# Another order of the attention loop on three engines, context copies on DVE, half-step sums, and an FFN mostly without Pool

**Profile.** The page is one execution under the profiler, slowest core; times in us unless marked ns, Lnnn a source line. Parts: engine busy times, 40 slices in busy tenths (PEclk is TensorE's granted clock), DMA queues, the critical chain, the costliest instruction groups (busy, mean ns, idle before and its releaser), DMA issues.

```text
span 648.3 us, 19271 instructions
## 1 busy us (share of the span) xinstructions
PE 609.1 (94%) x7561; PEld 417.6 (64%) x7561; DVE 551.2 (85%) x1027; ACT 526.2 (81%) x802; POOL 294.2 (45%) x436
## 2 busy tenths in 40 slices
PE   4999799999999999999999999999998999899998
PEld 3565466666666666666666666666665666889887
DVE  6997789998999899999998999899998998666832
ACT  3667699999999999999999999999999966342641
POOL 3586056228505721850573085247417565531521
PEclk9999999999999999999999999999999999899999
DMA  8988841440171145017113501721283233221021
GB/s 296 351 197 187 314 103 59 165 107 32 56 223 56 54 147 129 27 60 221 59 51 119 160 27 51 204 83 49 74 282 103 79 98 108 66 99 33 32 67 33
DMA packets 57796, 75.51 MB, mean 116 GB/s; under 512 B 5198, under 2 KB 49131, under 8 KB 55531
## 3 DMA queue, kind: packets, MB, share of 16 engines
q1 hardware_dynamic: 57706, 74.29, 38.0%
HBM read 51.13 MB, written 16.84 MB: 105 GB/s over the span
## 4 chain that ended last, share of the span: by engine, by line
PE 45%; DVE 24%; issue 7%; ACT 5%; POOL 4%; SPq 2%; DMA 1%; DVEq 0%; POOLq 0%; ACTq 0%
DVE prob L1174 18%; PE score L1429 10%; PE pv L1485 7%; PE trA L1485 6%; DVE probT L1154 3%; ACT prob L935 3%; PE pv L1468 3%; PE trA L1468 2%; PE score L1567 2%; PE trA L1591 1%; POOL gathered L780 1%; ACT probT L949 1%; PE trB L1591 1%; DMA cparts_scr<-cpart 1%; PE pv L1591 1%
## 5 line engine op out<-in xcount | busy, mean ns | idle before, releaser
L1174 DVE CUSTOM_DVE_ANT_0 prob<-score,mask 128x1024 f32<-128x1024 f32 x256 | 307.7, 1220 | 37.6 <-PE score L1429 34.4
L935 ACT ACTIVATE prob<-prob,minrow 128x2048 f32<-128x2048 f32 x128 | 256.5, 2004 | 7.6 <-POOL minrow L805 7.1
L1429 PE MATMUL score<-kst,qst 128*128 128x512 f32 x512 | 172.3, 437 | 10.7 <-DVE minhalf L1174 8.3
L805 POOL TENSOR_SCALAR minrow<-minhalf 128x1 f32<-128x1 f32 x128 | 37.3, 291 | 243.9 <-DVE minhalf L1174 242.7
L728 POOL TENSOR_SCALAR mask<-mask 128x256 f32<-128x256 int32 x112 | 120.9, 1080 | 9.0
L1429 PEld LDWEIGHTS score<-kst,qst 128*128 128x128 f32 x512 | 80.8, 187 | 56.2 <-DVE minhalf L1174 42.1
L1468 PEld LDWEIGHTS pv<-ident,prob 64*128 64x128 f32 x1024 | 72.9, 138 | 44.9 <-DVE probT L1154 15.8
L1468 PEld LDWEIGHTS trA<-ident,prob 64*128 64x128 f32 x1024 | 72.9, 138 | 40.5 <-DVE probT L1154 15.4
L1468 PE MATMUL pv<-ident,prob 64*128 64x64 f32 x1024 | 87.8, 226 | 8.5 <-ACT probT L949 5.1
L1468 PE MATMUL trA<-ident,prob 64*128 64x64 f32 x1024 | 87.9, 226 | 4.3 <-DVE probT L1154 1.1
L1468 PE MATMUL trB<-ident,prob 64*128 64x64 f32 x1024 | 88.9, 227 | 0.0
(11 more groups left out here) (162 smaller groups left out, 992.6 us busy)
## 6 DMA issues: line engine op xcount, KB each, us to landing
mask<-in_adj SPq DMA_DIRECT2D x8, 2048.0 KB, 9.3
cparts_scr<-cpart SPq DMA_DIRECT2D x64, 128.0 KB, 2.0
gathered<-cparts_scr SPq DMA_DIRECT2D x64, 128.0 KB, 2.8
qst<-parts_scr SPq DMA_DIRECT2D x28, 256.0 KB, 10.2
kst<-qst SPq DMA_DIRECT2D x48, 128.0 KB, 2.4
parts_scr<-mask SPq DMA_DIRECT2D x6, 512.0 KB, 5.9
ctx_scr<-gathered SPq DMA_DIRECT2D x16, 128.0 KB, 1.9
mask<-in_L_gnn_W SPq DMA_DIRECT2D x2, 1024.0 KB, 7.1
```

The lines of the kernel that those rows point to most:

```text
L805: pool.tensor_scalar(minrow[:, t % (MR // 2):t % (MR // 2) + 1], minhalf[:, 2 * t % MR:2 * t % MR + 1], minhalf[:, (2 * t + 1) % MR:(2 * t ...
L935: act.activation(a, a, ACT.Exp, bias=minrow[:, t % (MR // 2):t % (MR // 2) + 1], scale=-1.0, accum_out=denrow[:, p % 2, c, h:h + 1]).then_ ...
L1174: dve.tensor_tensor_reduce(out=prob[:, PLACE[t % PR], half * CH:(half + 1) * CH], in0=score[n % 2][:], in1=mask[:, p % 2, c, half * CH:(ha ...
L1429: mm = pe.matmul(score[n % 2][:, k * GT:(k + 1) * GT], qst[:, p % 2, h, c * P:(c + 1) * P], kst[:, h, at:at + GT], start=True, stop=True)
```

**Timings so far.**

| what | us |
|---|---|
| median of 3 runs | 649.24 (648.65 to 650.43) |
| profiled execution | 650.11, span 648.3 |
| busy in the span: PE, DVE, ACT, POOL | 609.1 (94%), 551.2 (85%), 526.2 (81%), 294.2 (45%) |
| busy in 65 us of the loop (280 to 345): PE, DVE, ACT, POOL | 62.44, 59.81, 62.38, 31.02 |
| busy in the 20 us from 540 to 560: PE, DVE, ACT, POOL | 17.26, 19.70, 11.79, 15.15 |
| one exp of 128x2048 on ACT, one ACT copy of 128x512, one ACT context copy of 128x256 | 2.004, 0.597, 0.382 |
| granted TensorE clock, whole span | 0.997 |

**Reference program.**

```python
h = relu(_layernorm(x))
hs, ht = layer_norm(h), layer_norm(h_target)      # ln1, masked by nodemask
q = (ht @ Wq + bq).reshape(T, 8, 32) / sqrt(32)
k = (hs @ Wk + bk).reshape(S, 8, 32)
v = (hs @ Wv + bv).reshape(S, 8, 32)
logits = where(adj != 0, einsum('thd,shd->hts', q, k), -1e30)
ctx = einsum('hts,shd->thd', softmax(logits), v).reshape(T, 256)
ht = layer_norm(ht + ctx @ Wo + bo)               # ln2
out = x + ht + gelu(ht @ W1) @ W2                 # W1: 256x1024, W2: 1024x256
```

**Change tried.** In the loop, DVE takes the context copy that ACT made. The pieces are in another order: PE issues the first two scores, then turns 0 and 1, the third score, the context product, the fourth score, and turns 2 and 3; DVE alternates minima and copies and ends with the copy of turn 2. At the end of the loop the output projection of group 0 goes ahead of the last head's turns, and all of that head's remaining copies are on ACT. The normalisation of the third group of contexts moves from the loop's end into the FFN, on Pool. The norm-2 transposes work on half partitions, and Pool's pieces of the FFN (two of eight `gelu_low` and `add_x` of each group) go to DVE. Pool adds the gathered parts two half steps earlier in a head group (`GATHER_AT`).

```diff
 SCALAR_FULLS = (1, 2, 5, 6, 7)
 PV_LAG = 2
-GATHER_AT = 6
+GATHER_AT = 4
 SUM_LAG = 2 * HG + GATHER_AT
 DEN_STEP = 3
...
             "p (c n) -> p c n", c=DC)
         cins = [cin0[:], cin1[:], cin2[:], cin_rest]
-        rsps.append(probT[:, :, :, :].rearrange("p b s t -> p (b s t)")[:, DC * GT:2 * DC * GT].rearrange(
-            "p (c n) -> p c n", c=DC))
+        rsps += [probT[:, :, :, :].rearrange("p b s t -> p (b s t)")[:, k * DC * GT:(k + 1) * DC * GT].rearrange(
+            "p (c n) -> p c n", c=DC) for k in (2, 1)]
         m1 = mask[:, 1, :, :].rearrange("p a n -> p (a n)")
         s2_bc, b2_bc, bo_bc = (rows2[:, k, :] for k in range(3))
         hid = m1[:, 1024:2048].rearrange("p (b d) -> p b d", d=D)
         xres = m1[:, 3072:4096].rearrange("p (b d) -> p b d", d=D)
-        ht2 = vals[:, 0:2 * GB, :]
+        ht2 = prob[:, 2, :].rearrange("p (b d) -> p b d", d=D)
...
             store_reciprocals(i, 0)
             store_part(i, H + 4)
-            sp.wait_ge(s_cn, NORM_PIECES)
-            spread_reciprocals(2)
             store_part(i, H + 5)
             store_sum(i, DC)
...
             sp.dma_start(xres, rows(x, 0)).then_inc(s_xr, 16)
             load_target(1)
+
+            sp.wait_ge(s_pv, NPAIR * H - 1)
+            spread_reciprocals(2)
             store_part(TRIPS, -2)
             store_part(TRIPS, -1)
             gather(TRIPS, -1)
             store_reciprocals(TRIPS - 1, 1)
+            load_target(2)
             store_sum(TRIPS, -1)
             for r in range(2):
...
                     sp.wait_ge(s_out, 16 * g)
                     sp.dma_start(xres, rows(x, g)).then_inc(s_xr, 16)
-                if g + 2 < NG:
+                if g == 1:
                     load_target(g + 2)
                 if g + 1 < NG:
...
                     if t % H == GATHER_AT and i * BCH // 2 + t >= SUM_LAG:
                         add_parts((i * BCH // 2 + t - SUM_LAG) // H)
-                    if fresh and 5 <= j < 5 + PIECES // 2:
+                    if fresh and j in CONVERT_AT:
                         load = 16 * (i + 2) if p == 1 else 16 * (i + 1)
-                        for k in (2 * (j - 5), 2 * (j - 5) + 1):
+                        for k in (2 * CONVERT_AT.index(j), 2 * CONVERT_AT.index(j) + 1):
                             convert(pp, k, (s_adj0, s_adj1)[pp], load)
                     if last and p == 1 and j >= SPLIT_FROM:
                         for n in range(SPLITS * (j - SPLIT_FROM), SPLITS * (j - SPLIT_FROM + 1)):
                             if n < 4 * WPIECES:
                                 split_weights(n // (2 * WPIECES), n // WPIECES % 2, n % WPIECES)
-                    if last and p == 1 and j >= NORM_FROM:
+                    if last and p == 1 and NORM_FROM <= j < NORM_FROM + 2:
                         normalise(j - NORM_FROM)
             body(0, False)
...
                 ins.then_inc(s_p3, 1)
                 pool.wait_ge(s_p3, step3[0])
-            def add_x(g):
-
-
-                pool.wait_ge(s_n3, GB * (g + 1))
-                pool.wait_ge(s_xr, 16 * (g + 1))
-                for j in range(GB):
-                    pool.tensor_tensor(xres[:, j, :], xres[:, j, :], ht2[:, g % 2 * GB + j, :], ALU.add).then_inc(s_xh, 1)
-
-            def gelu_low(g):
-
-                for f in POOL_LOW:
-                    pool.wait_ge(s_g, 2 * (FC * g + f + 1))
-                    pool.tensor_tensor(gell[:, f, :], gel[:, f, :], gelh[:, f, :].bitcast(F32),
-                                       ALU.subtract).then_inc(s_glp, 1)
-
             norm3(0)
-            add_parts(NPAIR * DC - 1)
-            for g in range(NG):
-                gelu_low(g)
-                add_x(g)
-                if g + 1 < NG:
-                    norm3(g + 1)
+            for g in range(NG - 1):
+                norm3(g + 1)
+
+                pool.wait_ge(s_n2, GB * (g + 2))
                 if g == 0:
+                    normalise(NG - 2)
+                    add_parts(NPAIR * DC - 1)
+                elif g == 1:
                     normalise(NG - 1)
         @block.scalar
...
                     exps(i, ROWS * (w - 1) + 1)
                     copy_full(i, w - 1, 2)
-                if due(PV_LAG):
-                    copy_context(i, w - PV_LAG)
                 if due(0):
                     exps(i, ROWS * w)
...
                 for w in range(BU):
                     step(i, w, False, False)
-            for w in range(PV_LAG):
-                step(TRIPS, w, False, True)
+            def copy_rest(j):
+
+
+                act.wait_ge(s_trD, (NPAIR * H - 1) * len(VECTOR_FULLS) + VECTOR_FULLS.index(j) + 1)
+                act.activation(half_of_turned(-1, j), turned_bank(-1, j), ACT.Copy).then_inc(s_evD, 1)
+
+            exps(TRIPS, -1)
+            copy_rest(0)
+            copy_full(TRIPS, -1, 1)
+            copy_full(TRIPS, -1, 2)
+            copy_rest(3)
+            copy_context(TRIPS, -2)
+            copy_rest(4)
+            for j in (5, 6, 7):
+                copy_full(TRIPS, -1, j)
             def mask3(g):
...
                                    scale=nmaskf[:, g * GB + j:g * GB + j + 1]).then_inc(s_n3, 1)
             def copy3(g):
-                for c in range(DC):
-                    act.wait_ge(s_t3, DC * g + c + 1)
+                for half in range(2):
+                    act.wait_ge(s_t3, 2 * g + half + 1)
                     if g == 0:
-                        act.wait_ge(s_cn, NORM_PIECES * (NG - 1))
+                        act.wait_ge(s_cn, NORM_PIECES * (NG - 2))
                     else:
                         act.wait_ge(s_f1, FC * g)
-                        act.wait_ge(s_c3l, DC * g)
-                    act.activation(hidTh[:, c, :], bank[2 + c], ACT.Copy).then_inc(s_c3, 1)
+                        act.wait_ge(s_c3l, 2 * g)
+                    act.activation(hidden_half(hidTh, half), hidden_bank(half), ACT.Copy).then_inc(s_c3, 1)
             def gelu(g):
                 for f in range(FC):
...
                         act.activation(dst, bank[4 + f % 2], ACT.Gelu_apprx_tanh).then_inc(s_g, 1)
             mask3(0)
+            copy_context(TRIPS, -1)
             copy3(0)
             for g in range(NG):
...
                     in1=mask[:, p % 2, c, half * CH:(half + 1) * CH], scale=1.0, scalar=HUGE,
                     op0=ALU.add, op1=ALU.min, accum_out=minhalf[:, n % MR:n % MR + 1]).then_inc(s_mx, 1)
+            def copy_context(i, u):
+
+                n = i * BU + u
+                dve.wait_ge(s_pv, n + 1)
+                wait(dve, s_cps[n % CR], 16 * (n // CR))
+                dve.tensor_copy(cpart[:, n % CR, :], product_place(u)[0][:, 0:PAIR]).then_inc(s_ctx, 1)
+
             def copy_reciprocals(pair, u):
                 dve.wait_ge(s_rt, pair + 1)
...
                 for w in range(BU):
                     step(i, w, False, False)
-            def centre(g):
-
-
-                if g == 0:
-                    dve.wait_ge(s_w1, 16)
-                dve.wait_ge(s_htin, 16 * (g + 1))
-                for j in range(GB):
-                    dve.scalar_tensor_tensor(htin[:, j, :], htin[:, j, :], mv_h[:, TARGETS[g], j, 0:1], s1_row[:],
-                                             ALU.subtract, ALU.mult).then_inc(s_cen, 1)
+            def add_x(g):
+
+
+                if g >= 0:
+                    dve.wait_ge(s_n3, GB * (g + 1))
+                    dve.wait_ge(s_xr, 16 * (g + 1))
+                    for j in range(GB):
+                        dve.tensor_tensor(xres[:, j, :], xres[:, j, :], ht2[:, g % 2 * GB + j, :],
+                                          ALU.add).then_inc(s_xh, 1)
             def middle(g):
...
                                              hid[:, j, :], ALU.mult, ALU.add).then_inc(s_h2, 1)
                 if g == 0:
-                    copy_full(TRIPS, -1, 4)
                     denominators(TRIPS, -1)
                 gelu_low(g - 1, 2)
...
                 gelu_low(g - 1, 6)
                 gelu_low(g - 1, 7)
+                add_x(g - 1)
                 dve.wait_ge(s_mv3, GB * (g + 1))
                 for j in range(GB):
                     dve.scalar_tensor_tensor(hid[:, j, :], hid[:, j, :], mv[:, b, j, 0:1], s2_bc,
                                              ALU.subtract, ALU.mult).then_inc(s_n1, 1)
+                if g == 1:
+                    back(0, 0)
                 dve.wait_ge(s_r3, g + 1)
                 for j in range(GB):
...
             def hidden_low(g):
-                for c in range(DC):
-                    dve.wait_ge(s_c3, DC * g + c + 1)
-                    dve.tensor_tensor(hidTl[:, c, :], bank[2 + c], hidTh[:, c, :].bitcast(F32),
+                for half in range(2):
+                    dve.wait_ge(s_c3, 2 * g + half + 1)
+                    dve.tensor_tensor(hidden_half(hidTl, half), hidden_bank(half), hidden_half(hidTh, half).bitcast(F32),
                                       ALU.subtract).then_inc(s_c3l, 1)
             def gelu_low(g, f):
```

(73 more changed lines are left out.)

**Forecast.** DVE was taken to bound the loop at 7.00 us per head instead of 7.13. Terms: -8 us in the loop, -2.5 up to the FFN, -1.5 in the FFN; 649.2 - 12 = 637 us, range 631 to 645.

**Effect.** The edit saved 3.2% of the run time.

The changed kernel takes 628.05 us (median of 4 runs, 627.48 to 630.64) against 648.94 us (median of 4 runs of the kernel before, taken beside them): ratio 0.968, 95% interval 0.966 to 0.971, so 20.9 us faster. The forecast was 637 (631 to 645): the direction held, the size did not. The profiled execution spans 626.0 us, with a granted TensorE clock of 0.997.

What follows compares the result with a forecast made beforehand.

Steps and rivals of the forecast that it cites:

- DVE would no longer wait for a score behind the context product: In the loop, the third score goes ahead of the context product, ending DVE's waits of about 0.5 us per head.
- DVE would then set the time: In the loop, DVE's minima, copies and small reciprocal work were put at 6.98 us per head.
- PE and ACT would fit: In the loop, ACT was put at most at 6.98 us per head, PE at about 6.6.
- a pure cost on DVE of 0.28 us: In the loop, the added context copy of 256 columns on DVE, estimated at half a 512-column copy of 0.56 us.
- the length of a head, 7.00 us: In the loop, a head falls from 7.13 to 7.00 us: 0.13 on some 61 heads, -8 us.
- A minimum with a large copy: In DVE's loop queue, 1.80 us between minima, split into 1.24 for the minimum and 0.56 for the 512-column copy.
- From the last head's start to the FFN: At the loop's end, the first output projection, put first, waits only for the minima: -2.5 us up to the FFN.
- In the FFN: PE's 1.8 us wait for group 0's first output add shrinks, DVE's added pieces use later groups' free time: -1.5 us.
- The strongest way to the other side: In the loop, DVE's context copy delays the fourth turn and minima; PE and DVE wait mutually, about 7.2 us per head: 654 us.

**Why the prediction was wrong in size.**

**The main cause.** Before the change a head was bound by a closed chain of 7.13 us through PE and DVE: context product, third score, minimum, copy, minimum, score, turn, and the next context product (start us, us, what):

```profile
287.87 1.86 PE pv L1485 x32
289.74 0.68 PE score L1429 x2
...
290.55 1.23 DVE prob L1174
...
291.78 0.48 DVE probT L1154
...
292.35 1.15 DVE prob L1174
...
293.64 0.73 PE score L1429 x2
...
295.01 1.86 PE trA L1485 x32
```

The change cuts this chain, and DVE's own queue becomes the limit, full at 64.98 of 65.00 us and 6.74 us per head on average (6.71 and 6.78 in turn). That shortens 62 heads from 446.2 to 428.3 us, 17.9 of the 20.9 us measured. It takes two parts together. With all of the change except that the context copy stayed on ACT, the kernel took 648.0 us and a head 7.18: the limit only moved to a chain through ACT (product 1.91, its copy 0.38, an exp 1.98, three copies 1.47, turn, score 0.66). With the old orders and only the copy moved to DVE, it took 648.9 us and a head 7.13: the first chain stands. The order takes the third score from between the context product and DVE's minimum, and thereby puts it ahead of the product, into the chain through ACT, which without it would be about 6.5 us (an estimate, 7.18 - 0.66); the copy's move then opens that chain. Each of the two runs with one part leaves the 62 heads at 446.0 us. No run tried DVE's alternation of minima and copies by itself.

**What held.** The prediction said that DVE would no longer wait for a score behind the context product, that DVE would then set the time, and that PE and ACT would fit. The trace shows all three, PE only just: by its pieces it was put at about 6.6 us per head, but in three regular heads of 6.73 us it is busy 6.72, and with the context product ahead of the third score, where a head has 7.85 us, it still is busy 6.71. So DVE and PE are both all but full now; by these numbers less work on DVE alone would gain very little (no run tried it). The prediction had not seen that the new order without the copy's move would be held by ACT at 7.18 us, and so took the move for a pure cost on DVE of 0.28 us. The runs show it as a condition.

**The step that failed: the length of a head, 7.00 us.** A minimum with a large copy was put at 1.80 us by their starts in the trace before; in DVE's new queue it is 1.74 to 1.78. (Over the loop, such pairs without a recorded wait average 1.80 us before and 1.75 after. Why the new queue is 0.05 us tighter no run shows.) With the context copy a minimum takes 1.47 to 1.52, as estimated. Three of the one and one of the other make 6.75, not 6.92. Then 0.06 was added for the reciprocals and 0.02 for nothing. A quarter of a microsecond is 16 us over some 62 heads: -8 was forecast, while the step from 7.13 to 6.745 is worth 0.385 x 62 = -23.9.

**A term that was missing: the heads that are not regular.** By their sums the heads took 446.2 us before and 428.3 after, that is about 4 us above 62 x 7.13 and about 10 above 62 x 6.745. So 6.0 us of the gain (23.9 less 17.9) were given back. One head of 11.47 us and one of 8.16, together 6.1 above the regular length, account for it; in both Pool waited for a gather by DMA (5.36 and 4.24 us) while the row minimum for exp stood behind it. The prediction did not look at Pool at all. With Pool's sums two half steps later both stalls went, but the kernel took 633.4 us, since the sums then delayed the mask of the next pair by 1.34 us, seven times. Beside the new places of the mask pieces the early sums are thus worth about 5 us, in spite of the two stalls.

**Terms that were too large.** From the last head's start to the FFN the change brought 1.5 us (2.5 forecast): the first projection starts sooner, but the two turns that stood ahead of it now follow it on PE, and the FFN still begins 15.4 us behind it, after 15.5. In the FFN it brought 1.0 us (1.5 forecast). There the forecast had one wait of PE go away, for the first output add of group 0, and put DVE's new pieces into time that later groups have free. The wait did go. It had cost more than its length: PE had stood for 1.77 us, resumed at 560.40, and the granted clock then read 0.50 from 562 to 564 us, the lower of its two levels (1.2 GHz), with a matmul every 0.21 us instead of every 0.12 from 561.3 to 564.7. That is about 1.5 us on top, by an estimate from the starts. But the free time was not all free: after the change PE waits 0.99 us for the first output add in each of two later groups (at 565.42 and 593.76), since in DVE's queue, which runs without a gap there, the four adds taken over from Pool (1.43 us) stand ahead of it; the granted clock stayed at 1.00. The lists of waits have both kernels (us in total, times, longest):

```profile
PE pv L1591 <- DVE mask L1297: 1.8, 1, 1.8
```

```profile
PE pv L1619 <- DVE mask L1325: 2.0, 2, 1.0
```

**A gain that was not in the sum:** the second head starts 1.8 us sooner. From the first head's start to the second it is 13.75 us in every run with the new order and 15.3 in the two with the old one.

**The strongest way to the other side** (PE and DVE waiting for each other at about 7.2 us per head) did not come, but it was no idle thought: with the context product issued ahead of the third score and DVE's new order kept, a head took 7.85 us and the kernel 689.8.

**What to carry to other kernels.**

When engines that all look nearly full keep each other in step, write down every closed chain through them, with its length, not only the one that the trace shows, and write them down again for the new order: here the swap that cut one chain lengthened another to 7.18 us, and whoever had tried either part alone would have dropped it. A spacing read in the old queue can be off in the new one (here 1.80 us against 1.75), and the doubt is multiplied by the pieces of a round and by the number of rounds. Moving work into time that an engine has free shortens nothing by itself, and it delays whatever stands behind it in that engine's queue. A change of queue order on one engine has to be read with the waits of the others, those that are stricter than the data need included.

**What the runs showed of the hardware.**

Some of DVE's passes over SBUF took much longer here while Pool worked in SBUF. Four passes of 128x256 (the norm's last step) took this long in group 1 before and after the change, in the timeline of DVE:

```profile
556.43 3.58 DVE L1289 SCALAR_TENSOR_TENSOR mask<-mask,rstd,rows 128x256 f32<-128x256 f32 x4
```

```profile
536.63 1.66 DVE L1317 SCALAR_TENSOR_TENSOR mask<-mask,rstd,rows 128x256 f32<-128x256 f32 x4
```

Before, Pool multiplied in SBUF from 556.19 for 3.53 us; after, it has nothing to do in that time. In groups 2 and 3 of the kernel before, where Pool stood still just then (at 586.82 and 613.91), the same four passes took 1.67 us each time. The same holds for the subtractions of the FFN, 1.00 us on average beside Pool (541 to 568 us of the kernel before) and 0.69 in the last group without it:

```profile
610.23 0.69 DVE L1339 TENSOR_TENSOR kst<-prob,kst 128x512 fp32r<-128x512 f32 x1 [0.72 <-ACT kst L1027]
```

So the pieces that DVE took from Pool were paid for by the speed that DVE gained: in the FFN it is busy 64.67 us before and 64.87 after, with the added pieces. The Trainium skill, page "SBUF — State Buffer", section "SBUF: two separate sides", says that a DVE instruction with two SBUF inputs and a GpSimd instruction take turns on a shared port, held for a whole instruction, if the GpSimd one reads SBUF. The doubled time fits that; no run here took Pool's work away alone.

PE was busy 62.44 of 65 us before and was not the limit: the same loop runs at 6.74 us per head instead of 7.13. The Trainium skill, page "Perfetto Trace Analysis", section "Identifying the Most-Contended Engine", calls the busy share of matmuls a poor measure of how close a kernel is to what the chip can do, because they are pipelined. This trace agrees in so far as a busy share of 96% left room for a head that is 5% shorter.

After one wait of 1.77 us in the FFN of the kernel before, PE ran at the lower level of its granted clock (0.50) for about 3.4 us; after the two waits of 0.99 us in the changed kernel the granted clock stayed at 1.00.
